# Splitting every table of a recommendation tower, and a new order of VectorE's, TensorE's and SP's work

## The chip, the cores and the metric

One core of one Trainium2 chip. The metric is the device time of one execution in microseconds (us), of which several runs are made; the median of three is the time of the kernel before. A profile is one further execution with the hardware profiler on.

## The reference, cut to what matters

```python
# 512 samples, 26 tables with rows of 128, ids [512, 26], dense [512, 128]
e = jnp.stack([tbl_0[ids[:, 0]], ..., tbl_25[ids[:, 25]]], axis=1)      # [512, 26, 128]
combined = jnp.concatenate([dense[:, None, :], e], axis=1)              # [512, 27, 128]
inter = jnp.einsum('bfd,bgd->bfg', combined, combined)                  # a 27x27 Gram matrix per sample
z = jnp.concatenate([dense, inter[:, iu, ju]], axis=1)                  # its 351 upper entries
h = jnp.concatenate([z, dense], axis=1)                                 # 607
h = relu(h @ W_top1 + b_top1)                                           # 512
h = relu(h @ W_top2 + b_top2)                                           # 256
y = h @ W_top3                                                          # 1
```

Eleven of the tables that have 1000 rows are called the one-hot tables below; the other 15 (12,500, 1250, 1000 or 125,000 rows) are gathered.

## The kernel before, in words

The 512 samples are four tiles of 128. `et` holds the 27 vectors of each sample, transposed, with the 128 dimensions on the partitions and 32 columns a sample.

**The table stage** fills `et` for all four tiles. A one-hot table is loaded whole (`raw`, 512 KB, line L308, five slots), its ids are loaded into all partitions (`ids_bc`, L293, 256 KB written, four slots), and its 1024 rows are worked on in eight chunks of 128. For each chunk VectorE compares ids with row numbers (`onehots`, L540: a 128x512 one-hot matrix, eight slots) and TensorE multiplies it with the chunk. A product in plain fp32 needs two half-steps at a slow pace (L380). Ten of the eleven tables are split instead: for each half of a table ScalarE rounds it to the fast format (`tab_hi`, L480), VectorE subtracts to get the rest (`tab_lo`, L527), and TensorE multiplies the one-hot with both parts (L387, L389). Table 0 alone is in `PLAIN` and is not split. Behind a table's eighth chunk its 128x512 result is copied from PSUM (banks 6 and 7 in turn) into `et` (L486 on ScalarE, L570 on VectorE). Chunk x is ("oh", x); half h is ("split", h); the copy is ("copy", table).

**The gathers** (L355) run on GpSimd beside that: one indirect DMA for each of 15 tables and each tile, 60 in all, in 16 groups of four, four, four and three. A group, once landed, is transposed by TensorE into bank 4 (L399) and copied into `et` by ScalarE or VectorE (L495, L574). `GROUP_BY` says which. Groups 0 to 3 belong to tile 0, groups 4 to 7 to tile 1, and so on; a group's slot among ten comes free with its transposes.

**The tail**, for each tile: `gram` (L419) makes the Gram matrices, 128 small products of 32x27, in eight pieces of 16 (each product is two half-steps in the trace); `evac` (L505, L584) moves one part of them from PSUM into `g_sb`, four parts of samples per tile, and `select` (L594) lays another part over it; `mlp1` (L436) is the first layer in four blocks, `relu` (L514) its activation, `bias2` and `mlp2` (L445, L453, L599) the second and third layers. A first-layer block of tile t waits for all four selections of that tile.

**What sets the order.** Every engine's order is written out by hand, in `PE_ORDER`, `ACT_ORDER` and `DVE_ORDER`; each engine does its list strictly in that order and waits on semaphores. SP's queue is in code order: it asks for a table's rows when the slot's former table is split, and for ids when their one-hots are made. Behind the last table come the halves of the dense weights, the first layer's weights in two loads of 512 KB (L311), the second layer's and the biases.

## Time and profile before

| | |
|---|---|
| runs of the kernel before | 119.10, 121.02, 122.32 us; median 121.02 |
| the profiled execution's own time | 119.07 us |
| its span, first to last instruction | 117.3 us |
| mean TensorE clock granted in the span | 0.956 of full |
| busy: TensorE, VectorE, ScalarE, GpSimd | 101.0, 75.9, 58.7, 72.3 us |
| DMA, mean over the span | 132 GB/s, 15.5 MB |

Busy time is the time in which an engine had an instruction in work; TensorE's products overlap each other, so their mean durations are longer than the pace at which they start. POOL is GpSimd, DVE is VectorE, ACT is ScalarE, PE is TensorE, PEld its weight loads. A chain of waits goes back from the last instruction to what released each one.

### The profile page before, as it was taken

To read this page: it belongs to the slowest core of one execution; us is meant where nothing else is said; L and a number is where in the kernel's file an instruction comes from. 1 tells how busy PE (TensorE), PEld (TensorE's weight loads), DVE (VectorE), ACT (ScalarE), POOL (GpSimd) and SP (SyncE) were. 2 spreads that over 40 slices of the span, in tenths; PEclk is the share of its full clock that TensorE was granted. 3 is DMA by queue.
4 is the path that set the end of the run, shared out by engine and by line. 5 is a ranking of instruction groups with operands and counts; after the bars stand their busy time and mean duration, and the time that the engine had idled before them with its cause. 6 is when DMAs were issued, how large, how long until landed. Compare 5 with 4: busy or idle time off the path is not lost.

```text
span 117.3 us, 3572 instructions
## 1 busy us (share of the span) xinstructions
PE 101.0 (86%) x1490; PEld 83.8 (71%) x1490; DVE 75.9 (65%) x191; ACT 58.7 (50%) x114; POOL 72.3 (62%) x68
## 2 busy tenths in 40 slices
PE   4979999995938999999969487498899999994991
PEld 4944588883817888788847276397899989992990
DVE  4299999999693899999963079635023851089001
ACT  7903596686653388642030046094739934284220
POOL 3778777787777777889977777777677300000000
PEclk9999999999995899999999869958999999999999
DMA  2899987598674649960013122213222100000000
GB/s 55 198 398 388 385 279 314 145 332 283 131 266 128 237 114 310 388 223 22 0 45 71 46 53 71 52 45 73 50 55 66 45 0 6 0 6 6 0 0 1
DMA packets 6688, 15.50 MB, mean 132 GB/s; under 512 B 1872, under 2 KB 2128, under 8 KB 6672
## 3 DMA queue, kind: packets, MB, share of 16 engines
q1 hardware_dynamic: 4752, 11.33, 28.8%
q0 software_dynamic: 1920, 3.94, 11.9%
q8 instruction: 12, 0.20, 0.7%
q14 instruction: 4, 0.03, 0.1%
HBM read 15.26 MB, written 0.00 MB: 130 GB/s over the span
## 4 chain that ended last, share of the span: by engine, by line
POOL 42%; PE 34%; issue 13%; DVE 4%; DMA 4%; DVEq 0%
POOL gathered L355 42%; PE acc L436 16%; PE acc L419 10%; PE acc L453 4%; PE acc L399 4%; DVE g_sb L594 3%; DMA gathered<-in_tbl,ids_i 2%; DMA ids_i<-in_ids 2%; DVE g_sb L584 1%; PE acc L445 1%; DVE acc L599 0%; DVEq L154 0%
## 5 line engine op out<-in xcount | busy, mean ns | idle before, releaser
L355 POOL DMA_INDIRECT gathered<-in_tbl,ids_i x60 | 71.3, 1189 | 19.3 <-issue 18.0
L540 DVE TENSOR_SCALAR onehot<-ids_bc,rowid 128x512 fp32r<-128x512 int32 x88 | 37.1, 482 | 4.8 <-PE acc L389 2.3
L387 PE MATMUL acc<-onehot,tab_hi 128*128 128x512 f32 x80 | 33.1, 414 | 0.0
L389 PE MATMUL acc<-onehot,tab_lo 128*128 128x512 f32 x80 | 32.0, 400 | 0.0
L594 DVE COPY_PREDICATED g_sb<-in_ring,acc 27x128 f32<-27x128 int32 x48 | 14.2, 296 | 10.9 <-ACT g_sb L505 10.2
L495 ACT ACTIVATE et<-acc 128x512 f32<-128x512 f32 (+1 forms) x12 | 12.7, 1056 | 14.0 <-PE acc L399 14.0
L505 ACT ACTIVATE g_sb<-acc 27x128 f32<-27x128 f32 x52 | 14.0, 269 | 9.5 <-PE acc L419 8.8
L387 PEld LDWEIGHTS acc<-onehot,tab_hi 128*128 128x128 f32 x80 | 15.6, 195 | 3.5 <-issue 0.2
L389 PEld LDWEIGHTS acc<-onehot,tab_lo 128*128 128x128 f32 x80 | 15.6, 195 | 3.3 <-issue 0.2
L436 PE MATMUL acc<-g_sb,w_sb 128*128 128x128 f32 x128 | 17.8, 284 | 0.0
L480 ACT ACTIVATE tab_hi<-raw 128x512 fp32r<-128x512 f32 x20 | 12.4, 643 | 10.0 <-DMA raw<-in_oh_tables 5.0
L419 PE MATMUL acc<-et 128*32 128x27 f32 x1024 | 14.1, 204 | 2.9 <-issue 2.5
L399 PE MATMUL acc<-ident,gathered 128*128 128x128 f32 x60 | 10.4, 294 | 7.2 <-DMA gathered<-in_tbl,ids_i 6.3
L436 PEld LDWEIGHTS acc<-g_sb,w_sb 128*128 128x128 f32 x128 | 16.4, 201 | 0.0
L419 PEld LDWEIGHTS acc<-et 128*32 128x32 f32 x1024 | 12.2, 120 | 5.4 <-issue 4.6
L486 ACT ACTIVATE et<-acc 128x512 f32<-128x512 f32 x10 | 11.3, 1127 | 8.2 <-PE acc L389 8.2
L399 PEld LDWEIGHTS acc<-ident,gathered 128*128 128x128 f32 x60 | 7.3, 148 | 9.2 <-issue 8.1
L527 DVE TENSOR_TENSOR tab_lo<-raw,tab_hi 128x512 fp32r<-128x512 f32 x20 | 13.0, 681 | 1.2 <-ACT tab_hi L480 1.1
L514 ACT ACTIVATE h1t_sb<-acc,b_sb 128x128 f32<-128x128 f32 x16 | 5.8, 367 | 10.3 <-PE acc L436 10.1
L436 PE MATMUL acc<-dense,w_sb 128*128 128x128 f32 x32 | 6.9, 297 | 1.6 <-DVE g_sb L594 1.6
L574 DVE COPY et<-acc 128x512 f32<-128x512 f32 (+1 forms) x4 | 4.1, 1014 | 5.9 <-PE acc L399 5.9
L380 PE MATMUL acc<-onehot,raw 128*128 128x512 f32 x16 | 7.3, 599 | 0.6 <-DMA raw<-in_oh_tables 0.6
(28 smaller groups left out, 52.0 us busy)
## 6 DMA issues: line engine op xcount, KB each, us to landing
raw<-in_oh_tables SPq DMA_DIRECT2D x11, 512.0 KB, 5.6
ids_bc<-in_ids_t SPq DMA_DIRECT2D x11, 256.0 KB, 4.7
w_sb<-in_w1g SPq DMA_DIRECT2D x2, 512.0 KB, 7.1
gathered<-in_tbl,ids_i POOLq DMA_INDIRECT x60, 4.2
w_sb<-in_w SPq DMA_DIRECT2D x1, 512.0 KB, 8.7
...
```

What stands on the lines that cost most here:

```text
L355: pool.indirect_dma_start(out=gathered[:, g % GATHER_SLOTS, a * DIM:(a + 1) * DIM], out_offset=None, in_=tables[s], in_offset=bass.Indirec ...
L387: nc.tensor.matmul(oh_bank(i), tab_hi[:, h % TAB_SLOTS, cc * DIM:(cc + 1) * DIM], rows, start=(c == 0), stop=False)
L389: last = nc.tensor.matmul(oh_bank(i), tab_lo[:, h % TAB_SLOTS, cc * DIM:(cc + 1) * DIM], rows, start=False, stop=(c == CHUNKS - 1))
L399: last = nc.tensor.transpose(bank(4)[:, a * P:(a + 1) * P], gathered[:, g % GATHER_SLOTS, a * DIM:(a + 1) * DIM], ident[:, :])
L419: last = nc.tensor.matmul(gram_dst(n, s, j), e, e[:, 0:F], start=True, stop=True)
L436: last = nc.tensor.matmul(h1_bank(c), w1_sb[:, k, c * P:(c + 1) * P], x, start=(n == 0), stop=(n == KT))
L480: nc.scalar.activation(tab_hi[:, h % TAB_SLOTS, :], raw[:, raw_slot(i), half * HALF:(half + 1) * HALF], ACT.Copy)\
L495: nc.scalar.activation(et_group(g), group_cols(g), ACT.Copy).then_inc(trans_copied["A"], 1)
L505: last = nc.scalar.activation(g_block(n, s, q), gram_block(n, s, SPAN + KT * q), ACT.Copy)
L527: nc.vector.tensor_tensor(tab_lo[:, h % TAB_SLOTS, :], raw[:, raw_slot(i), half * HALF:(half + 1) * HALF], f32(tab_hi[:, h % TAB_SLOTS, :] ...
L540: nc.vector.tensor_scalar(onehot[:, x % OH_SLOTS, :], ids_bc[:, i % IDS_SLOTS, :], rowid[:, c:c + 1], None, ALU.is_equal).then_inc(onehot_ ...
L594: last = nc.vector.copy_predicated(g_block(n, s, q), mask, gram_block(n, s, KT * q))
```

## The change

- Table 0 is split like the others (`PLAIN` is empty), so there are 22 halves for 20.
- VectorE's order in the table stage: one subtraction behind four one-hots throughout (the first behind five). Before, runs were between 1 and 21 one-hots long.
- TensorE's groups of transposes stand at other places among the chunks, and the order of the tail is another.
- The copies of groups 7, 8, 9, 14 and of table 9 go from VectorE to ScalarE, those of groups 10 and 12 from ScalarE to VectorE; three parts of evacuation change sides too.
- Gram 0 (tile 0) is computed with two samples in one product, 64x54, 64 products for 128; the blocks off the diagonal are not used. It takes PSUM banks 0 to 3. Gram 1 goes to banks 6 and 7, gram 2 to 0 and 1, gram 3 to 6 and 7; the first layer's results move from banks 6 and 7 to 2 and 3.
- The first layer's weights are loaded in four loads of 256 KB, one behind each of the tables 7 to 10; the dense features one table earlier.

```diff
-PLAIN = [0]
+PLAIN = []
...
-GRAM_BANKS = 4
-GRAM_WIDE = JOBS * QUAD // 512
-GRAM_PARTS = GRAM_BANKS // GRAM_WIDE
+
+WIDE = (0,)
+GRAM_BANKS = [(0, 4), (6, 8), (0, 2), (6, 8)]
...
-EVAC_BY = ["AVVA", "AAAA", "AAAA", "VAAA"]
-
-GROUP_BY = "AAAAAAAVVVAAAAVA"
-ONEHOT_BY = "AAAAAAAAAVA"
+EVAC_BY = ["AVAA", "AVVA", "AAAA", "VAAA"]
+
+GROUP_BY = "AAAAAAAAAAVAVAAA"
+ONEHOT_BY = "AAAAAAAAAAA"
...
-    ("oh", 47), ("oh", 48), ("oh", 49), ("oh", 50), ("oh", 51), ("oh", 52), ("oh", 53), ("oh", 54), ("oh", 55),
-    ("split", 13), ("split", 14), ("split", 15), ("split", 16), ("oh", 56), ("oh", 57), ("oh", 58), ("oh", 59),
...
+        def gram_dst2(n, h, j):
+            v = gram_bank(n)[2 * QUAD * h:2 * QUAD * (h + 1), 2 * QUAD * j:2 * QUAD * j + 2 * F]
+            return v.rearrange("p (s f) -> p s f", f=F)
+
...
+        def et_pair(x, h):
+            return et[:, (x * SPG + 2 * h) * QUAD:(x * SPG + 2 * h + 2) * QUAD]
...
-            v = gram_bank(n)[QUAD * s:QUAD * s + F, :].rearrange("p (j c) -> p c j", c=QUAD)
+            step, c = (2 * QUAD, s % 2 * F + c) if n in WIDE else (QUAD, c)
+            v = gram_bank(n)[QUAD * s:QUAD * s + F, 0:JOBS * step].rearrange("p (j c) -> p c j", c=step)
...
-            return bank(6 + c % 2)[:, 0:P]
+            return bank(2 + c % 2)[:, 0:P]
...
-            def load_w1(k0, k1):
-                sp.dma_start(w1_sb[:, k0:k1, :], w1g[:, k0:k1, :]).then_inc(w1_in, 16)
+            def load_w1(k):
+                if k < KT:
+                    sp.dma_start(w1_sb[:, k, :], w1g[:, k, :]).then_inc(w1_in, 16)
...
-                if r == 7:
+                if r == 6:
                     sp.dma_start(dense[:, :], dense_t).then_inc(dense_in, 16)
+                if r >= 7:
+
+                    load_w1(r - 7)
...
-            load_w1(0, 2)
-            load_w1(2, KT)
...
-                    for s in range(SPG):
+                    for h in range(SPG // 2 if n in WIDE else 0):
+                        e = et_pair(n * JOBS + j, h)
+                        last = nc.tensor.matmul(gram_dst2(n, h, j), e, e.rearrange("p (s f) -> p s f", f=QUAD)[:, :, 0:F],
+                                                start=True, stop=True)
+                    for s in range(0 if n in WIDE else SPG):
```

VectorE from one-hot 42 to the end of the table stage, before: `onehot` is a one-hot (L540), `tab_lo` a subtraction (L527).

```order
L540 TENSOR_SCALAR onehot<-ids_bc,rowid 128x512 x14
L527 TENSOR_TENSOR tab_lo<-raw,tab_hi 128x512 x4
L540 TENSOR_SCALAR onehot<-ids_bc,rowid 128x512 x21
L527 TENSOR_TENSOR tab_lo<-raw,tab_hi 128x512 x3
L540 TENSOR_SCALAR onehot<-ids_bc,rowid 128x512 x11
L565 TENSOR_TENSOR w_sb<-w_sb,raw 128x512
L570 COPY et<-acc 128x512
L574 COPY et<-acc 128x3x128
```

The end of the table stage now (one-hots are L558, subtractions L545); pairs like the first two rows reach back to its start:

```order
L558 TENSOR_SCALAR onehot<-ids_bc,rowid 128x512 x4
L545 TENSOR_TENSOR tab_lo<-raw,tab_hi 128x512
L558 TENSOR_SCALAR onehot<-ids_bc,rowid 128x512 x4
L545 TENSOR_TENSOR tab_lo<-raw,tab_hi 128x512
L558 TENSOR_SCALAR onehot<-ids_bc,rowid 128x512 x3
L583 TENSOR_TENSOR w_sb<-w_sb,raw 128x512
L602 COPY g_sb<-acc 27x4x32 x4
L612 COPY_PREDICATED g_sb<-in_ring,acc 27x4x32 x12
```

The runs of 14, 21 and 11 one-hots are cut into fours, with one subtraction between; VectorE's copies behind `w_sb` (the sum of the dense weights) are gone from here.

TensorE around group 9, before: `ident,gathered` is a group's transposes, `et` the Gram products, `b_bc` the bias.

```order
L445 MATMUL acc<-b_bc,ident 128x256
L399 MATMUL acc<-ident,gathered 128x128 x4
L419 MATMUL acc<-et 32x27 x80
L399 MATMUL acc<-ident,gathered 128x128 x4
L419 MATMUL acc<-et 32x27 x96
L399 MATMUL acc<-ident,gathered 128x128 x4
L419 MATMUL acc<-et 32x27 x64
L399 MATMUL acc<-ident,gathered 128x128 x3
L419 MATMUL acc<-et 32x27 x16
```

And now:

```order
L413 MATMUL acc<-ident,gathered 128x128 x4
L463 MATMUL acc<-b_bc,ident 128x256
L433 MATMUL acc<-et 64x54 x32
L413 MATMUL acc<-ident,gathered 128x128 x4
L433 MATMUL acc<-et 64x54 x32
L437 MATMUL acc<-et 32x27 x80
L413 MATMUL acc<-ident,gathered 128x128 x4
L437 MATMUL acc<-et 32x27 x32
L454 MATMUL acc<-dense,w_sb 128x128
L454 MATMUL acc<-g_sb,w_sb 128x128 x4
L413 MATMUL acc<-ident,gathered 128x128 x3
```

Group 9 stands behind four wide pieces instead of five narrow ones (32 wide products for 80), group 10 behind the rest of gram 0 and five pieces of gram 1, and the whole first layer of tile 0 stands ahead of gram 2.

## Rows read from the trace of the kernel before

**Rows 1.** The page's chain by line, and one piece of the chain (start, us, what).
```profile
POOL gathered L355 42%; PE acc L436 16%; PE acc L419 10%; PE acc L453 4%; PE acc L399 4%; DVE g_sb L594 3%; DMA gathered<-in_tbl,ids_i 2%; DMA ids_i<-in_ids 2%; DVE g_sb L584 1%; PE acc L445 1%; DVE acc L599 0%; DVEq L154 0%
...
63.75 2.50 DMA gathered<-in_tbl,ids_i
```

**Rows 2.** Windows of GpSimd's L355: stretch, length, busy (count), clock, DMA share, GB/s.
```profile
2.90:65.00 62.10, 50.51 (x38) 0.97 0.66 220
11.80:24.60 12.80, 10.06 (x9) 1.00 0.80 282
58.70:92.30 33.60, 25.59 (x27) 0.90 0.23 57
```

**Rows 3.** Timeline of GpSimd: start, us, what, idle before.
```profile
6.82 1.26 POOL L355 DMA_INDIRECT gathered<-in_tbl,ids_i  x1 [0.30 <-issue]
...
26.99 1.69 POOL L355 DMA_INDIRECT gathered<-in_tbl,ids_i  x1 [0.30 <-issue]
...
48.57 3.66 POOL L355 DMA_INDIRECT gathered<-in_tbl,ids_i  x1 [0.30 <-issue]
52.53 5.86 POOL L355 DMA_INDIRECT gathered<-in_tbl,ids_i  x1 [0.30 <-issue]
```

**Rows 4.** Timeline of VectorE in the table stage.
```profile
5.90 4.05 DVE L540 TENSOR_SCALAR onehot<-ids_bc,rowid 128x512 fp32r<-128x512 int32 x10 [2.04 <-DMA ids_bc<-in_ids_t]
...
43.67 8.43 DVE L540 TENSOR_SCALAR onehot<-ids_bc,rowid 128x512 fp32r<-128x512 int32 x21
52.03 1.88 DVE L527 TENSOR_TENSOR tab_lo<-raw,tab_hi 128x512 fp32r<-128x512 f32 x3
53.84 4.43 DVE L540 TENSOR_SCALAR onehot<-ids_bc,rowid 128x512 fp32r<-128x512 int32 x11
58.19 0.67 DVE L565 TENSOR_TENSOR w_sb<-w_sb,raw 128x512 f32<-128x512 f32 x1
```

**Rows 5.** Windows: stretch, length, busy PE, PEld, DVE, ACT, POOL, clock, DMA share, GB/s.
```profile
46.00:50.00 4.00, 4.00 (x21) 3.19 (x21) 4.00 (x11) 2.52 (x5) 3.39 (x3) 1.00 1.01 385
52.00:58.40 6.40, 6.40 (x31) 5.31 (x30) 6.40 (x16) 1.15 (x1) 6.09 (x2) 1.00 0.05 13
32.80:39.20 6.40, 4.07 (x14) 3.13 (x13) 4.13 (x11) 2.83 (x4) 4.94 (x5) 0.73 0.67 229
```

**Rows 6.** Waits between 24 and 40 us: total, times, longest.
```profile
PE acc L399 <- DMA gathered<-in_tbl,ids_i: 3.6, 2, 2.3
```

**Rows 7.** Prices of the table stage: timeline, window of L387, groups by line.
```profile
7.31 6.28 PE L380 MATMUL acc<-onehot,raw 128*128 128x512 f32 x14 [0.61 <-DMA raw<-in_oh_tables]
...
53.70:59.62 5.92, 5.07 (x14) 2.44 (x13) 1.00 0.04 11
...
L480 ACT ACTIVATE tab_hi<-raw 128x512 fp32r<-128x512 f32 x20 | 12.4, 643 | 10.0 <-DMA raw<-in_oh_tables 5.0
...
60.04 1.03 ACT L486 ACTIVATE et<-acc 128x512 f32<-128x512 f32 x1 [6.47 <-PE acc L389]
```

**Rows 8.** The tail: timelines of TensorE and VectorE, and pieces of the chain.
```profile
61.95 2.68 PE L419 MATMUL acc<-et 128*32 128x27 f32 x160
66.38 1.08 PE L399 MATMUL acc<-ident,gathered 128*128 128x128 f32 x4 [1.75 <-DMA gathered<-in_tbl,ids_i]
...
98.05 1.29 PE L419 MATMUL acc<-et 128*32 128x27 f32 x128
...
88.56 0.44 PE acc L399 x4
...
94.95 1.73 PE acc L453 x8
...
97.00 1.12 PE acc L436 x10
...
103.02 1.17 DVE L584 COPY g_sb<-acc 27x128 f32<-27x128 f32 x4 [5.78 <-PE acc L419]
104.22 3.73 DVE L594 COPY_PREDICATED g_sb<-in_ring,acc 27x128 f32<-27x128 int32 x12
```

More of the change, by code:

```diff
@@ L114 @@
 ACT_ORDER = [
-    ("zeros",), ("split", 0), ("split", 1), ("split", 2), ("split", 3), ("group", 0), ("split", 4), ("copy", 0),
-    ("split", 5), ("split", 6), ("group", 1), ("split", 7), ("copy", 1), ("split", 8), ("split", 9), ("copy", 2),
-    ("group", 2), ("split", 10), ("dense",), ("copy", 3), ("group", 3), ("split", 11), ("split", 12), ("split", 13),
-    ("copy", 4), ("group", 4), ("split", 14), ("split", 15), ("copy", 5), ("split", 16), ("group", 5), ("copy", 6),
-    ("split", 17), ("split", 18), ("group", 6), ("split", 19), ("copy", 7), ("copy", 8), ("copy", 10),
@@ L120 @@
-    ("evac", 0, 0), ("evac", 0, 3), ("group", 10), ("group", 11), ("evac", 1, 0), ("evac", 1, 1), ("relu", 0, 0),
-    ("evac", 1, 2), ("group", 12), ("evac", 1, 3), ("relu", 0, 1), ("relu", 0, 2), ("relu", 0, 3), ("evac", 2, 0),
-    ("relu", 1, 0), ("group", 13), ("evac", 2, 1), ("evac", 2, 2), ("relu", 1, 1), ("evac", 2, 3), ("relu", 1, 2),
-    ("relu", 1, 3), ("group", 15), ("relu", 2, 0), ("relu", 2, 1), ("relu", 2, 2), ("evac", 3, 1), ("evac", 3, 2),
-    ("relu", 2, 3), ("evac", 3, 3), ("relu", 3, 0), ("relu", 3, 1), ("relu", 3, 2), ("relu", 3, 3),
+    ("zeros",), ("split", 0), ("split", 1), ("split", 2), ("split", 3), ("split", 4), ("split", 5), ("copy", 0),
@@ new lines @@
+    ("group", 0), ("split", 6), ("split", 7), ("split", 8), ("copy", 1), ("split", 9), ("group", 1), ("split", 10),
+    ("split", 11), ("copy", 2), ("split", 12), ("group", 2), ("dense",), ("split", 13), ("copy", 3), ("split", 14),
+    ("group", 3), ("split", 15), ("copy", 4), ("split", 16), ("group", 4), ("split", 17), ("copy", 5),
+    ("split", 18), ("group", 5), ("copy", 6), ("split", 19), ("split", 20), ("copy", 7), ("split", 21),
+    ("group", 6), ("copy", 8), ("group", 7), ("copy", 9), ("copy", 10), ("group", 8), ("group", 9), ("evac", 0, 0),
@@ L146 @@
+    ("group", 10), ("evac", 1, 1), ("evac", 1, 2), ("select", 1, 0), ("select", 1, 1), ("group", 12),
+    ("select", 1, 2), ("mlp2", 0), ("select", 1, 3), ("select", 2, 0), ("select", 2, 1), ("select", 2, 2),
+    ("select", 2, 3), ("mlp2", 1), ("evac", 3, 0), ("select", 3, 0), ("select", 3, 1), ("select", 3, 2),
+    ("select", 3, 3), ("mlp2", 2), ("mlp2", 3),
 ]
@@ L334, in _ @@
             sp.wait_ge(y_out, 16)
-        W1_IN = 16 * 2
+        W1_IN = 16 * KT
         @block.gpsimd
```

37 lines of the change are left out of this document (20 added, 17 removed), and 46 rows, old and new, of tables (DVE_ORDER, PE_ORDER).

## The prediction

> **What bounds the kernel now.** The chain of waits came first [rows 1]. Its largest part, 42%, is GpSimd's line L355, the 60 gathers, then TensorE's L436, L419 and L453. In order of time it is a string of gathers up to 63.75 us; the 38th, issued there, lands at 66.25 and releases the transposes of group 9, the second group of tile 1. From there the chain runs on TensorE to the end. TensorE had been ready for them 1.75 us earlier [rows 8]. So there are two stages: up to 66.4 us GpSimd sets the time, with TensorE 1.75 behind it, and after it TensorE does, with the last gathers close.
>
> Next, what a gather costs. Free of VectorE's table work, 27 start in 33.6 us: 1.25 each, 0.95 busy and 0.30 between [rows 2]. The first 38 needed 62.1 us; at 1.25 they would have needed 47.5. So 14.6 us are lost while VectorE works on tables. Two gathers hold 7.6 of them: those of 48.57 and 52.53 took 3.66 and 5.86 us [rows 3]. Beside them on VectorE stand 21 one-hots without a break from 43.67, then three subtractions, then 11 one-hots [rows 4]. The first of the two ended at 52.23, 0.2 behind the first subtraction; the second at 58.39, 0.2 behind the last one-hot. DMA can't be the reason: its share from 52.0 to 58.4 was 0.05 [rows 5]. So a long run of one-hots starves GpSimd. Short runs do less: from 11.8 to 24.6 (one-hots in runs of 2 to 5, and the start of a longer one) nine gathers started in 12.8 us, 1.42 each [rows 2].
>
> The Trainium skill ("SBUF — State Buffer", Who interferes with whom) says that a VectorE operation in a 2-port mode, `tensor_scalar` among them, and a GpSimd operation lock each other out of a shared port for one whole instruction. By it alone a gather waits for one one-hot, 0.4 us; the rows with 3.66 and 5.86 disagree on size, for nine and more one-hots passed.
>
> Last, the table stage on the other engines. One-hots start every 0.396 us (11 in 53.84 to 58.19), subtractions every 0.602 (three in 52.03 to 53.84) [rows 4]. VectorE worked from 5.90 to 58.19 [rows 4], 52.3 us, of which its own work is 88 x 0.396 + 20 x 0.602 = 46.9; 5.4 are waits. TensorE lost 3.6 us at two groups whose gathers had not landed, and ran the stretch 35.6 to 39 partly at the lower clock level, 0.73 of full over 32.8 to 39.2 [rows 5, 6].
>
> **The change, part by part.**
> Table 0 split. Before, eight plain products of 0.86 us (14 of the 16 half-steps took 6.28 us, so 0.43 each) [rows 7], 6.9 us; now 16 products at 0.23 [rows 7], 3.7 us: TensorE saves 3.2. The start is later: the rows land at 7.31, ScalarE needs 0.6, VectorE another 0.7 [rows 7], so the first product is at 8.6 and not 7.31: +1.3. ScalarE and VectorE get two more operations each, 1.3 and 1.2 us.
>
> Table stage. VectorE's work becomes 88 x 0.396 + 22 x 0.602 = 48.1 us, from 5.90 to 54.0 without waits. TensorE's is 88 x 0.457 (two products; 13 chunks in 5.92 us [rows 7]) = 40.2 plus nine groups at 0.5 = 44.7, from 8.6 to 53.3. Per four chunks VectorE needs 2.19 and TensorE 1.83 plus 0.2 for groups, so VectorE leads. Of the 5.4 us of waits, the 3.6 behind late gathers should mostly go, since the groups stand later in TensorE's order (group 3 behind chunk 35, was 31; group 4 behind 46, was 41) and gathers come earlier. I keep 2.5: VectorE ends at 56.5, TensorE's chunks at 57.2 (59.8 before). Bounds: 54.6 with no wait, 60 if all stay.
>
> The alternation. Every run is now four one-hots (1.6 us) with a subtraction between, up to the end. For a gather's period this gives at best the free 1.25 and, if each gather passes only once per cycle of VectorE, 2.19. The nearest rows are the nine at 1.42, but their mix had more subtractions per one-hot than 1 in 4, and the worst of the short-run kind, 1.69 busy at 26.99 [rows 3], makes 1.99, so I take 1.48. The fourth gather starts at 6.82 as before [rows 3]; the 38th then 34 x 1.48 later, at 57.1 (63.75 before). It lands 2.5 later, at 59.6.
>
> Weights. Four loads of 256 KB now follow tables 7 to 10 on SP's queue instead of two of 512 KB behind all tables. Behind each stands the next table's ids and rows. A table then brings 768 + 256 KB and about three gathers of 64 KB in 4.4 us, 270 GB/s, where 46 to 50 us moved 385 [rows 5]; a table's rows are requested four tables ahead. I cost it at 0, under those slots; without them each load holds the next rows back by 256 KB at 385 GB/s, 0.7 us, 2.7 in all.
>
> Wide products. Gram 0 has 64 products of 64x54 for 128 of 32x27; each counts as two half-steps. Before group 9, 160 narrow ones took 2.68 us, 16.8 ns each; in gram 3, 128 took 1.29, 10.1 ns [rows 8]. Gram 0 is thus 4.3 us. The wide one has 128 half-steps. From below, at 10.1 ns: 1.3. From above: a half-step of a full product with 128 columns costs 0.112 (ten in 1.12) [rows 8]; 54/128 of it with no overlap of the two halves is 0.047: 6.0. With the halves overlapped it would be 3.0, at the pace of 16.8 it would be 2.2. I take 2.6: -1.7, ends -3.0 and +1.7. Half of it, 1.3, stands before group 9, where five narrow pieces stood with 2.68. The Trainium skill ("TensorEngine Tiling (Array Packing)", Instruction Overhead) has a matmul of 1 column take as long as one of 60; by that rule the wide gram is the 2.2, 0.4 under my sum.
>
> Group 9 then starts at the later of 59.6 (its gathers) and TensorE's own road: 57.2, the copy of table 10 (1.03, ScalarE) [rows 7], four wide pieces (1.3): 59.5. With 0.4 for the bias and hand-overs, 60.0 for 66.4: -6.4.
>
> The rest. From group 9 to the end of gram 3, 103.0 - 66.4 = 36.6 before. TensorE's work now, by the rows [rows 8]: five groups of four at 0.44 and two of three at 0.33, 2.9; half the wide gram 1.3; grams 1 and 2 at a middle pace of 15 ns, 7.7; gram 3 2.5; 11 blocks of the first layer at 1.12, 12.3; two second layers 3.5; one bias of four such half-steps' columns 0.4: 30.6. The same count for before (three narrow pieces of gram 0, 1.5) is 30.8, so 5.8 went in waits and at the lower clock level. Now I keep 3.8 of loss: GpSimd frees 22 x 1.25 = 27.5 behind the 38th gather, so the 60th starts at 84.6 and lands at 87.1, and TensorE, with 25.5 of that work ahead of it, reaches group 15 at 85.5 plus its losses: level. And gram 0, ending at 61.7, has its selections (0.93 each, behind evacuations of 1.12 to 1.17 [rows 8], one after another) done at 66.5, where TensorE stands at their first user, the first layer of tile 0, at 65.5. So 34.4, and gram 3 ends at 94.4. Bounds 32 and 37.
>
> Behind gram 3 nothing changes: 14.3 us to the span's end (103.0 to 117.3). Span 108.7. The profiled execution before was 119.07 for 117.3, so 110.5; the median of the runs is 1.95 above the profiled one, and I add half: **111.5 us**, against 121.02.
>
> **Rivals.**
> *The table stage, not the gathers, sets group 9 (0.17).* VectorE's 5.4 us of waits stay. For it: ScalarE also takes four copies that VectorE made, and splits wait behind copies in its order. Against: two of the waits came from late gathers. VectorE ends at 59.4, TensorE's chunks at 60.1, group 9 is at 62.9: 2.9 later, 114.4 us.
> *The alternation frees nothing net (0.09).* At a period of 1.75 the 38th gather starts where it did, since then 28.6 gathers fit into the time to 57 us and the rest follow at 1.25. For it: the gather of 26.99 took 1.69 beside two subtractions and four one-hots. With the tail's 2.1 us won it is 118.0, without them 120.1; I take 119.
> *Both kinds of operation hold GpSimd back (0.12), slower.* The gather of 52.53 had 1.3 us of subtractions ahead of the next one-hot, more than its 0.95, and did not finish in them. If a gather passes once in a VectorE cycle of 2.19, 23 start from 6.82 to 57, eleven more follow at 1.25, and the 38th is at 70.8, 7.0 later than before: group 9 at 73.3, span 122.0, time 124.8. It decides above a period of 1.75. Against: in 11.8 to 24.6 no gather took over 1.5. The same section of the Trainium skill supports this rival in part: two SBUF inputs (the subtraction has them) contend with a GpSimd operation that reads SBUF, and a gather reads its ids; it also says that descriptor writing needs the write side, which a subtraction leaves free. The end of the gather at 52.23, inside the subtractions, speaks for the second half.
> Dearer wide products (+3.4 on my sum) lie inside the first case.
>
> **How the numbers follow.** The forecast has 0.62; its own range is 107.5 (period 1.35, cheap wide gram, no waits) to 115. With the rivals 0.17, 0.09 and 0.12 the range 107 to 119 leaves out the slower case, part of the second rival and 0.03 at the low end. Within 2% (118.6 to 123.4, what the measurement can tell from no change) lie most of the second rival and a little of the third; faster takes forecast and first rival: 0.79, 0.10, 0.11.
>
> **What would show it.** Right: no gather over about 2 us; the 38th starts at 55.5 to 59; group 9 at 60 and gram 3's end near 94.4; TensorE's waits for gathers in the table stage well under 3.6. Wrong: gathers of 1.9 us in step with VectorE's cycle (third rival); VectorE ending at 59 or later (first); wide half-steps over 0.03 us each; ScalarE's splits waiting for raw rows (weights' loads); a new stretch at the lower clock level behind the later first product.

## Result and profile after

| | before | changed |
|---|---|---|
| median of the runs on the same chip | 120.56 us (119.1 to 122.32, 4 runs) | 123.16 us (122.25 to 125.03, 4 runs) |
| profiled execution | 119.07 us | 123.54 us |
| its span | 117.3 us | 121.7 us |

The ratio is 1.0325, 95% interval 1.0238 to 1.0412: the changed kernel is slower. Some executions of either kernel are a few per cent longer than its fastest, and every ratio here compares the faster ones alone, so it can differ from the ratio of two medians. The forecast of 111.5 us, the range of 107 to 119 and the sign were wrong. In the span 13.0 us are missing against the forecast of 108.7.

Two lines of the page of the changed kernel (the chain that ended last, by line; the gathers' group) answer to [rows 1]:

```profile
POOL gathered L369 27%; PE acc L454 12%; PE acc L401 7%; PE acc L403 7%; PE acc L437 6%; DVE g_sb L612 5%; DMA gathered<-in_tbl,ids_i 5%; PE acc L471 4%; PE acc L433 3%; PE acc L413 3%; ACT g_sb L523 2%; DVE g_sb L602 2%; DMA ids_i<-in_ids 
...
L369 POOL DMA_INDIRECT gathered<-in_tbl,ids_i x60 | 74.7, 1244 | 19.2 <-issue 18.0
```

The chain still begins with gathers, but their share has fallen from 42% to 27%: it leaves them at 42 us and follows TensorE from there, as the chain rows below show. The gathers did not get cheaper: 1244 ns each on the mean, where the mean was 1189 before (71.3 us for 60). The timeline of GpSimd (start, us, what, idle before) shows where:

```profile
6.75 1.28 POOL L369 DMA_INDIRECT gathered<-in_tbl,ids_i  x1 [0.30 <-issue]
8.33 1.14 POOL L369 DMA_INDIRECT gathered<-in_tbl,ids_i  x1 [0.30 <-issue]
9.78 1.88 POOL L369 DMA_INDIRECT gathered<-in_tbl,ids_i  x1 [0.30 <-issue]
11.96 1.88 POOL L369 DMA_INDIRECT gathered<-in_tbl,ids_i  x1 [0.30 <-issue]
...
37.30 2.48 POOL L369 DMA_INDIRECT gathered<-in_tbl,ids_i  x1 [0.30 <-issue]
...
42.27 1.88 POOL L369 DMA_INDIRECT gathered<-in_tbl,ids_i  x1 [0.30 <-issue]
44.45 0.94 POOL L369 DMA_INDIRECT gathered<-in_tbl,ids_i  x1 [0.30 <-issue]
...
58.73 1.88 POOL L369 DMA_INDIRECT gathered<-in_tbl,ids_i  x1 [0.30 <-issue]
...
66.98 0.94 POOL L369 DMA_INDIRECT gathered<-in_tbl,ids_i  x1 [0.30 <-issue]
```

And the timeline of VectorE (L558 is the one-hots, L545 the subtractions):

```profile
8.48 1.67 DVE L558 TENSOR_SCALAR onehot<-ids_bc,rowid 128x512 fp32r<-128x512 int32 x4
10.06 0.68 DVE L545 TENSOR_TENSOR tab_lo<-raw,tab_hi 128x512 fp32r<-128x512 f32 x1
10.67 1.67 DVE L558 TENSOR_SCALAR onehot<-ids_bc,rowid 128x512 fp32r<-128x512 int32 x4
...
37.58 1.28 DVE L545 TENSOR_TENSOR tab_lo<-raw,tab_hi 128x512 fp32r<-128x512 f32 x2
...
50.54 0.49 DVE L558 TENSOR_SCALAR onehot<-ids_bc,rowid 128x512 fp32r<-128x512 int32 x1 [6.51 <-PE acc L403]
...
57.43 1.66 DVE L558 TENSOR_SCALAR onehot<-ids_bc,rowid 128x512 fp32r<-128x512 int32 x4
59.02 0.68 DVE L545 TENSOR_TENSOR tab_lo<-raw,tab_hi 128x512 fp32r<-128x512 f32 x1
59.62 1.67 DVE L558 TENSOR_SCALAR onehot<-ids_bc,rowid 128x512 fp32r<-128x512 int32 x4
...
65.18 0.68 DVE L583 TENSOR_TENSOR w_sb<-w_sb,raw 128x512 f32<-128x512 f32 x1
```

What to see in these two: VectorE's cycle is four one-hots and one subtraction, 8.48 to 10.67, 2.19 us. The gathers of 9.78, 11.96 and 58.73 take 1.88, and with the 0.30 between them they start every 2.18: one gather in each cycle. Thirteen gathers of the table stage took 1.88, and two more 2.67 (at 14.15) and 2.48 (at 37.30). The phase is the same in each of the fifteen. The run from 57.43 has its one-hots at 57.43, 57.83, 58.22 and 58.62 by the stride of 0.396; the gather of 58.73 starts 0.1 into the last of them, stays through the subtraction of 59.02 and ends at 60.61, 0.2 behind the start of the third one-hot of the next run (59.62 + 0.79 = 60.41). A gather that starts inside a subtraction, as that of 8.33, takes 1.09 to 1.14. The one of 2.48 shows what the subtraction adds: the order has one subtraction behind four one-hots except in one place, behind one-hot 52, where two stand together (37.58). The gather of 37.30 passed both and took 0.60 more than 1.88, one subtraction. Each of VectorE's unbroken stretches began with gathers of 1.0 to 1.4 before they fell in step, so over these stretches the mean period was 1.8 to 2.1. Between 44.0 and 50.5 VectorE stood, and the gathers took 0.94 at once (44.45).

The 38th gather, issued at 63.75 before and forecast for 57.1, starts at 66.98. Yet it was not what group 9's transposes waited for. The chain in order of time (start, us, what) around 42 us:

```profile
42.27 6.16 DMA gathered<-in_tbl,ids_i
...
48.56 1.08 PE acc L413 x4
49.65 0.43 PE acc L401
```

The last gather of group 5, issued at 42.27, ran 1.88 on GpSimd and landed 6.16 behind its issue, at 48.43. TensorE, whose order has this group behind chunk 54, had nothing else to do. Two lines of the waits (us in total, times, longest) and windows (length, busy of PE, PEld, DVE, ACT and POOL with counts, clock, DMA share, GB/s):

```profile
PE acc L413 <- DMA gathered<-in_tbl,ids_i: 10.2, 3, 6.7
DVE onehot L558 <- PE acc L403: 10.2, 4, 6.5
```

```profile
44.00:46.00 2.00, 0.00 (x0) 0.00 (x0) 0.03 (x1) 0.00 (x0) 1.39 (x3) 1.00 0.99 377
46.00:48.00 2.00, 0.00 (x0) 0.00 (x0) 0.00 (x0) 0.00 (x0) 1.59 (x2) 0.65 0.88 287
...
50.00:52.00 2.00, 2.00 (x6) 1.52 (x5) 1.02 (x2) 2.00 (x3) 1.54 (x2) 0.50 0.18 41
```

TensorE did nothing from 41.9 to 48.56; VectorE, eight one-hots ahead, ran out of slots at 44.0 and lost 6.51 us of its total of 10.2. The granted clock was 0.65 in 46 to 48 us, while TensorE still stood, and 0.50, the 1.2 GHz level, when it worked again: the products from 49.65 to 53.5 took 0.43 each instead of 0.23, some 1.8 us more for the nine in the chain. VectorE's one-hots and subtractions ended at 65.18 instead of the forecast 56.5 (the sum of the dense weights, which the forecast left out, follows): own work 48.1 as forecast, 10.2 of waits instead of 2.5, and 1.0 in one-hots that ran longer.

Last, the timeline of TensorE in the tail (L403 is the last chunk, L433 the wide products, L413 transposes of groups, L437 narrow products, L454 the first layer):

```profile
66.93 0.40 PE L403 MATMUL acc<-onehot,tab_lo 128*128 128x512 f32 x1
...
68.66 2.08 PE L433 MATMUL acc<-et 128*64 128x54 f32 x64 [0.47 <-ACT et L504]
70.67 0.66 PE L413 MATMUL acc<-ident,gathered 128*128 128x128 f32 x4
...
77.29 0.59 PE L437 MATMUL acc<-et 128*32 128x27 f32 x45 [0.76 <-issue]
78.49 0.46 PE L454 MATMUL acc<-dense,w_sb 128*128 128x128 f32 x2 [0.61 <-DVE g_sb L612]
...
91.27 0.26 PE L437 MATMUL acc<-et 128*32 128x27 f32 x7 [1.32 <-issue]
...
95.35 0.49 PE L454 MATMUL acc<-dense,w_sb 128*128 128x128 f32 x2 [0.57 <-ACT h1t_sb L532]
...
106.38 1.06 PE L437 MATMUL acc<-et 128*32 128x27 f32 x101 [0.50 <-issue]
```

The last chunk starts at 66.93, where the prediction had its end at 57.2. The wide products (two halves of 2.08, from 68.66 and 71.26) wait 0.47 for the copy of table 10, and group 9's transposes start at 70.67 with no wait of their own: TensorE's own road was the later, by some 1.2 us if the 38th gather took the 2.50 of [rows 1] from 66.98 to land. From group 9 to the end of gram 3 at 107.4 it is 36.7 us, against 36.6 before [rows 8] and 34.4 forecast. So the 13.0 us are 10.7 in the table stage and 2.3 in the tail.

### The profile page after: what moved, and what is told of

It is laid out like the page before. It is cut to its first block, busy times and chain, and to the rows that moved or that the text cites. A ratio compares the mean times of both kernels' runs of the same rounds, so it can differ in the third digit from the quotient of the medians.

```text
span 121.7 us, 3323 instructions
## 1 busy us (share of the span) xinstructions
PE 99.4 (82%) x1362; PEld 83.1 (68%) x1362; DVE 74.9 (62%) x194; ACT 62.1 (51%) x115; POOL 75.7 (62%) x68
## 4 chain that ended last, share of the span: by engine, by line
PE 43%; POOL 27%; issue 10%; DVE 7%; DMA 6%; ACT 4%; DVEq 0%
POOL gathered L369 27%; PE acc L454 12%; PE acc L401 7%; PE acc L403 7%; PE acc L437 6%; DVE g_sb L612 5%; DMA gathered<-in_tbl,ids_i 5%; PE acc L471 4%; PE acc L433 3%; PE acc L413 3%; ACT g_sb L523 2%; DVE g_sb L602 2%; DMA ids_i<-in_ids 1%; ACT et L513 1%; ACT et L504 1%
## 5 line engine op out<-in xcount | busy, mean ns | idle before, releaser
L369 POOL DMA_INDIRECT gathered<-in_tbl,ids_i x60 | 74.7, 1244 | 19.2 <-issue 18.0
L558 DVE TENSOR_SCALAR onehot<-ids_bc,rowid 128x512 fp32r<-128x512 int32 x88 | 37.6, 482 | 12.2 <-PE acc L403 10.2
L401 PE MATMUL acc<-onehot,tab_hi 128*128 128x512 f32 x88 | 37.1, 422 | 1.8 <-DVE tab_lo L545 1.6
L403 PE MATMUL acc<-onehot,tab_lo 128*128 128x512 f32 x88 | 35.5, 404 | 0.0
L513 ACT ACTIVATE et<-acc 128x512 f32<-128x512 f32 (+1 forms) x14 | 14.6, 1040 | 18.5 <-PE acc L413 18.3
L401 PEld LDWEIGHTS acc<-onehot,tab_hi 128*128 128x128 f32 x88 | 17.3, 196 | 7.9 <-DVE tab_lo L545 3.3
L403 PEld LDWEIGHTS acc<-onehot,tab_lo 128*128 128x128 f32 x88 | 17.3, 196 | 3.2
L413 PE MATMUL acc<-ident,gathered 128*128 128x128 f32 x60 | 9.9, 287 | 10.2 <-DMA gathered<-in_tbl,ids_i 10.2
L454 PE MATMUL acc<-g_sb,w_sb 128*128 128x128 f32 x128 | 16.9, 275 | 0.0
L602 DVE COPY g_sb<-acc 27x128 f32<-27x128 f32 x16 | 4.5, 284 | 18.8 <-PE acc L437 11.0
L413 PEld LDWEIGHTS acc<-ident,gathered 128*128 128x128 f32 x60 | 7.2, 146 | 12.5 <-issue 11.6
L454 PEld LDWEIGHTS acc<-g_sb,w_sb 128*128 128x128 f32 x128 | 15.6, 192 | 0.0
L545 DVE TENSOR_TENSOR tab_lo<-raw,tab_hi 128x512 fp32r<-128x512 f32 x22 | 14.9, 682 | 0.0
L437 PE MATMUL acc<-et 128*32 128x27 f32 x768 | 10.1, 195 | 3.0 <-issue 2.6
L437 PEld LDWEIGHTS acc<-et 128*32 128x32 f32 x768 | 8.4, 109 | 4.9 <-issue 4.3
L454 PE MATMUL acc<-dense,w_sb 128*128 128x128 f32 x32 | 6.7, 290 | 2.9 <-DVE g_sb L612 2.2
L454 PEld LDWEIGHTS acc<-dense,w_sb 128*128 128x128 f32 x32 | 5.1, 190 | 3.9 <-DVE g_sb L612 2.0
```

Source lines behind the costliest of these rows:

```text
L369: pool.indirect_dma_start(out=gathered[:, g % GATHER_SLOTS, a * DIM:(a + 1) * DIM], out_offset=None, in_=tables[s], in_offset=bass.Indirec ...
L401: nc.tensor.matmul(oh_bank(i), tab_hi[:, h % TAB_SLOTS, cc * DIM:(cc + 1) * DIM], rows, start=(c == 0), stop=False)
L403: last = nc.tensor.matmul(oh_bank(i), tab_lo[:, h % TAB_SLOTS, cc * DIM:(cc + 1) * DIM], rows, start=False, stop=(c == CHUNKS - 1))
L413: last = nc.tensor.transpose(bank(4)[:, a * P:(a + 1) * P], gathered[:, g % GATHER_SLOTS, a * DIM:(a + 1) * DIM], ident[:, :])
L437: last = nc.tensor.matmul(gram_dst(n, s, j), e, e[:, 0:F], start=True, stop=True)
L454: last = nc.tensor.matmul(h1_bank(c), w1_sb[:, k, c * P:(c + 1) * P], x, start=(n == 0), stop=(n == KT))
```

## Experiments

Each was timed beside the kernel before on its own chip: 119.74 (7 runs) for the first four, 119.44 (8 runs) for the fifth to eighth, 120.31 (25 runs) for the last four.

**1. The alternation alone.** The kernel before with its 20 subtractions each set behind four one-hots (thirteen at the start, and two subtractions together in one place); nothing else changed. The edit, cut:

```diff
-    ("oh", 9), ("oh", 10), ("split", 0), ("split", 1), ("oh", 11), ("oh", 12), ("oh", 13), ("split", 2),
...
+    ("oh", 9), ("oh", 10), ("oh", 11), ("oh", 12), ("split", 0), ("oh", 13), ("oh", 14), ("oh", 15), ("oh", 16),
+    ("split", 1), ("oh", 17), ("oh", 18), ("oh", 19), ("oh", 20), ("split", 2), ("oh", 21), ("oh", 22), ("oh", 23),
```

> The kernel before with one part of the change alone: VectorE alternates four one-hots and one subtraction (20 subtractions, table 0 still unsplit). Theory A (the cycle of four one-hots and one subtraction lets a gather through once per cycle): many gathers of 1.88 us busy, 2.18 between starts; the 38th gather starts at 65 to 69 us (63.75 before), ratio to before 1.01 to 1.05. Theory B (the later first product, the loads of weights or the order of TensorE make the loss): gathers at 1.25 to 1.45, ratio 0.96 to 1.00.

Measured: 122.65 us (5 runs), ratio 1.0293 (1.0088 to 1.0499). The profile is that of the longest of the five runs, 125.89. Eight gathers took 1.88 and one 2.68; TensorE waited 8.4 us for gathers (longest 5.6), against 6.3 (longest 2.3) in the kernel before; the last chunk ran at 66.9. The 38th gather started at 62.93, a little earlier than before, so the loss came by the late groups in the table stage and not by the 38th. The alternation by itself makes the kernel slower, by an amount that agrees with the whole change's, though the interval reaches from 0.9 to 5%.

**2. The change without the alternation.** The changed kernel with before's uneven runs, all 22 subtractions kept:

```diff
-    ("oh", 8), ("split", 1), ("oh", 9), ("oh", 10), ("oh", 11), ("oh", 12), ("split", 2), ("oh", 13), ("oh", 14),
...
+    ("oh", 8), ("split", 1), ("oh", 9), ("oh", 10), ("split", 2), ("split", 3), ("oh", 11), ("oh", 12), ("oh", 13),
```

> The changed kernel with the uneven runs of one-hots of the kernel before on VectorE (22 subtractions, all else as changed). Theory A: hardly any gather at 1.88 us, but two to four long ones (3 to 6 us) in the long runs; TensorE waits for gathers in the table stage 3 to 5 us instead of 10.2; span 116 to 119, ratio to before 0.97 to 1.00. Theory B: the loss stays, ratio 1.02 to 1.04.

Measured: 119.91 us (117.09 to 121.11, 4 runs), not told apart from before; no ratio was formed. One gather of 1.88, one of 2.49 and one of 4.06, 38th at 62.31, last chunk at 59.88, waits for gathers 7.1 us in five, 4.9 of them in the table stage for the 3 to 5 of theory A. Together with the first run: what makes the change slow is the alternation, and the rest of the change is about level with the kernel before.

**3. Weights behind the tables.** The changed kernel with its four loads of the first layer's weights behind all tables and rows:

```diff
-                if r >= 7:
-
-                    load_w1(r - 7)
...
+            for k in range(KT):
+                load_w1(k)
```

> The changed kernel with the four loads of the first layer's weights behind all tables, as before. Theory C (the earlier loads delay the landing of gathers and of tables): the gather of 42.27 us lands within 3.5 us and not 6, TensorE's 6.7 us wait at group 5 falls under 3, ratio 0.98 to 1.00. Theory A: the loads at 40 to 47 us only grow, group 5 waits 6 to 9 us, ratio 1.03 to 1.05.

Measured: 122.21 us (4 runs), ratio 1.0161 (0.995 to 1.0371); seven gathers of 1.88, four longer, waits for gathers 9.1 us, longest 4.9. The interval holds both no effect and the whole loss: inconclusive. The long wait got shorter (6.7 to 4.9) but did not go, between the under 3 of theory C and the 6 to 9 of theory A.

**4. Narrow products in tile 0.**

```diff
-WIDE = (0,)
+WIDE = ()
```

> The changed kernel with gram 0 in 128 narrow products instead of 64 wide ones. The wide ones took 2.08 us for 64 half-steps twice, 4.1 us in all, where narrow ones take 2.4 to 4.3. If the wide products cost nothing (prediction's term was -1.7), the time stays within 1 us of the changed kernel's, ratio 1.02 to 1.04; if they cost up to 1.7, ratio 1.01 to 1.02.

Measured: 125.78 us (4 runs), ratio 1.0548 (1.0293 to 1.0803). TensorE's timeline of this run, first half of gram 0:

```profile
67.00 1.82 PE L437 MATMUL acc<-et 128*32 128x27 f32 x128 [0.46 <-ACT et L504]
```

The ratio lies above both cases of the expectation. Gram 3 ended at 109.0, so the grams' stretch was 42.0 us against 38.7 (68.66 to 107.4) in the changed kernel: 3.3 more without wide products. Windows of the two stretches, this run's first and the changed kernel's second (length, busy of the five engines, clock, DMA share, GB/s):

```profile
67.00:109.00 42.00, 35.77 (x1178) 32.19 (x1178) 17.21 (x54) 19.05 (x53) 20.41 (x22) 0.92 0.15 39
68.66:107.40 38.74, 34.38 (x1051) 31.16 (x1051) 17.22 (x54) 19.07 (x53) 20.33 (x22) 1.00 0.17 42
```

The 3.3 are not the products' own time at full clock: the first half of the narrow ones took 1.82, the wide ones of the same half 2.08. TensorE stood for issue 5.7 us in five places ahead of narrow products here, and 2.6 in three in the changed kernel, which is 3.1 more; it was busy 1.4 longer, at a clock of 0.92 for 1.00; and it did without the changed kernel's 1.2 of waits for a selection and for ScalarE. These are two single profiles, and whether the clock fell because of the gaps is not shown.

**5. One-hots without subtractions.** The 22 subtractions are left out, and each chunk multiplies the high part twice instead of the high and the low part, so the low parts of the tables are missing from the output. TensorE's work is the same.

```diff
-                pe.wait_ge(tab_lo_ready, h + 1)
+                pe.wait_ge(tab_hi_ready, h + 1)
...
-                last = nc.tensor.matmul(oh_bank(i), tab_lo[:, h % TAB_SLOTS, cc * DIM:(cc + 1) * DIM], rows,
+                last = nc.tensor.matmul(oh_bank(i), tab_hi[:, h % TAB_SLOTS, cc * DIM:(cc + 1) * DIM], rows,
```

> The changed kernel without the subtractions (the low parts are left out; TensorE multiplies the high part twice, so its work is the same): VectorE's table stage is 88 one-hots in one run, 35 us where TensorE does not hold it. Theory D (only one-hots hold a gather, a subtraction lets it through): without subtractions most gathers of the stage wait, several over 3 us, the 38th starts at 60 us or later. Theory E (what costs is the cycle: a gather that meets a subtraction first and then one-hots loses 0.9 us; a run alone costs one boundary of 0.33): no gather of 1.88; gathers of 1.28, 1.58 between starts, beside a few long ones.

Measured: a single run, 113.89 us, span 112.1. Timelines of GpSimd and of VectorE:

```profile
5.62 1.27 POOL L365 DMA_INDIRECT gathered<-in_tbl,ids_i  x1 [0.31 <-issue]
7.20 1.28 POOL L365 DMA_INDIRECT gathered<-in_tbl,ids_i  x1 [0.30 <-issue]
```

```profile
5.50 7.04 DVE L554 TENSOR_SCALAR onehot<-ids_bc,rowid 128x512 fp32r<-128x512 int32 x17 [1.58 <-DMA ids_bc<-in_ids_t]
```

In 17 one-hots without a break the gathers took 1.27 to 1.31, one every 1.58, which is four strides of 0.396: four one-hots for one gather. No gather of this run took over 1.31. VectorE later stood often for slots, so this is not one long run as in [rows 4]; but a run of one-hots alone does not make a gather of 3.66 or 5.86 in every case, and no run here shows what does.

**6. One-hots with two inputs.** The same work by another instruction, two inputs as the subtraction has:

```diff
-                nc.vector.tensor_scalar(onehot[:, x % OH_SLOTS, :], ids_bc[:, i % IDS_SLOTS, :],
-                                        rowid[:, c:c + 1], None, ALU.is_equal).then_inc(onehot_ready, 1)
+                nc.vector.tensor_tensor(onehot[:, x % OH_SLOTS, :], ids_bc[:, i % IDS_SLOTS, :],
+                                        rowid[:, c:c + 1].to_broadcast([P, OH_COLS]), ALU.is_equal)\
+                  .then_inc(onehot_ready, 1)
```

> The changed kernel with each one-hot made by the two-input operation (tensor_tensor with the row numbers repeated), the kind and the pace of the subtractions, so VectorE's stage is 110 x 0.60 = 66 us. Theory D: nothing holds the gathers: all at 0.94 to 1.1 us, 1.25 to 1.3 between starts, the 38th starts at 49 to 52 us, TensorE never waits for a gather, span 118 to 125 since VectorE now sets the stage (it ends at 72). Theory F (both kinds hold a gather, the third rival of the prediction): gathers of 1.3 to 1.9 us remain through the stage and the 38th starts after 60.

Measured: a single run, 132.07 us, span 130.3, over the expected 118 to 125. Timelines of GpSimd and VectorE:

```profile
8.20 0.94 POOL L369 DMA_INDIRECT gathered<-in_tbl,ids_i  x1 [0.30 <-issue]
...
49.45 0.94 POOL L369 DMA_INDIRECT gathered<-in_tbl,ids_i  x1 [0.30 <-issue]
```

```profile
9.45 2.58 DVE L558 TENSOR_TENSOR onehot<-ids_bc,rowid 128x512 fp32r<-128x512 int32 x4
```

Every gather from 8.20 on took 0.94 or 0.95, although VectorE worked without a break with two-input operations and the one-hots cost 0.62 each; the 38th started at 49.45. TensorE's longer span is VectorE's (last one-hot at 74). So a two-input operation never held a gather, and only the one-hots in their first form did. The third rival's reason, that both kinds hold GpSimd back, falls, although its rhythm came true. The rule of the Trainium skill ("SBUF — State Buffer", Who interferes with whom) that two SBUF inputs contend with a GpSimd operation that reads SBUF does not show in these gathers; its other rule, the lock by 2-port operations, agrees with where the holding is.

**7. Eight one-hots, two subtractions.** The same mix in longer runs:

```diff
...
+    ("oh", 28), ("oh", 29), ("oh", 30), ("oh", 31), ("oh", 32), ("split", 8), ("split", 9), ("oh", 33), ("oh", 34),
+    ("oh", 35), ("oh", 36), ("oh", 37), ("oh", 38), ("oh", 39), ("oh", 40), ("split", 10), ("split", 11), ("oh", 41),
```

> The changed kernel with eight one-hots and two subtractions in turn (same counts, cycle 4.37 us). Theory E: of about three gathers in a cycle one loses 0.9 us: mean 1.45 to 1.6 between starts, the 38th at 57 to 62, ratio to before 0.97 to 1.00. Theory D: one gather a cycle held 1 to 2 us by the longer run, mean about 1.7, ratio 1.00 to 1.03.

Measured: 123.82 us (4 runs), ratio 1.0309 (1.0205 to 1.0414). Theory E's period of 1.45 to 1.6 did not come. The 38th gather started at 64.03, a mean of 1.68 from the fourth at 6.77, so the mean and the ratio are those of theory D. GpSimd's timeline, beside eight one-hots from 16.26 and two subtractions:

```profile
17.56 2.07 POOL L368 DMA_INDIRECT gathered<-in_tbl,ids_i  x1 [0.30 <-issue]
19.94 1.69 POOL L368 DMA_INDIRECT gathered<-in_tbl,ids_i  x1 [0.30 <-issue]
```

VectorE's cycle is now 4.37 (8 x 0.396 + 2 x 0.602), and two gathers fill it: 2.07 + 0.30 + 1.69 + 0.30 = 4.36. Where this holds (13.2 to 21.9 and 30.3 to 39 us) the period is again 2.18. So a single subtraction behind four one-hots is not needed for it; the gathers fall into step with a cycle of which their own time and pause make a whole part. But here the step was also lost: from 54.2 to 65.6 us, with VectorE unbroken, eight gathers started 1.63 apart.

**8. Groups later in TensorE's order.** Groups 1 to 7 stand 6 to 12 chunks later, ScalarE's copies with them:

```diff
-    ("oh", 41), ("oh", 42), ("oh", 43), ("oh", 44), ("oh", 45), ("oh", 46), ("group", 4), ("oh", 47), ("oh", 48),
...
+    ("oh", 50), ("oh", 51), ("oh", 52), ("oh", 53), ("oh", 54), ("oh", 55), ("oh", 56), ("group", 4), ("oh", 57),
```

> The changed kernel with groups 1 to 7 of transposes 6 to 12 chunks later in the orders of TensorE and ScalarE (VectorE's alternation kept). If the loss comes only through TensorE standing at a late group and holding VectorE, the table stage ends at 58 to 60 us for 66.9 and the time falls to 117 to 119. If GpSimd's supply is the limit, VectorE then runs unbroken to 56 and the gathers keep 2.18: about 27 have started by 57, the 38th starts at 67 to 71 and the time stays at 121 to 125.

Measured: 124.72 us (4 runs), ratio 1.04 (1.0306 to 1.0494). TensorE's timeline:

```profile
65.42 1.09 PE L413 MATMUL acc<-ident,gathered 128*128 128x128 f32 x4 [4.42 <-DMA gathered<-in_tbl,ids_i]
...
67.29 3.67 PE L433 MATMUL acc<-et 128*64 128x54 f32 x64
```

The second case of the expectation came. The table stage now ended at 59.7, 7 us earlier, but VectorE, no longer stopped, held GpSimd back longer: nine gathers of 1.88, five longer, and the 38th at 67.82. TensorE stood 4.42 before group 8, the clock fell again (3.67 for the wide products that take 2.08 elsewhere), and the gram began at 67.3. So the order of the groups only chooses where the time is waited; the supply of gathers is the limit.

**9. Three and five one-hots in turn.** If the loss comes from gathers that fall in step with VectorE's cycle (a lock, in what follows), another run length breaks it, with the same work and the same cycle of 4.37 for two subtractions. From the third subtraction on:

```diff
+    ("oh", 8), ("split", 1), ("oh", 9), ("oh", 10), ("oh", 11), ("split", 2), ("oh", 12), ("oh", 13), ("oh", 14),
+    ("oh", 15), ("oh", 16), ("split", 3), ("oh", 17), ("oh", 18), ("oh", 19), ("split", 4), ("oh", 20), ("oh", 21),
```

> The changed kernel with runs of three and five one-hots in turn for four and four behind one-hot 8, one subtraction behind each (same counts, mean cycle 2.18 us). Theory E (rule from e5 to e7: a gather that starts under a one-hot waits for its end, and for the subtraction too where that comes next; 0.64 us later it needs the end of a one-hot again, and finishes 0.2 behind that): the phase can't lock; gathers at 1.09 to 1.28, about 1.46 between starts, none or a few at 1.88, the 38th at 56 to 60, TensorE's waits for gathers in the table stage under 4 us, time 115 to 119, ratio to before 0.96 to 0.99. Theory G (one gather per VectorE cycle on average whatever the run lengths): mean 2.18 while VectorE is unbroken, the 38th at 64 to 68, time 121 to 124.

Measured: 118.56 us (115.01 to 120.1, 12 runs), span 113.2 in the profile, which is that of the fastest run, 115.01. Timelines of GpSimd, VectorE and, in the tail, TensorE:

```profile
18.16 1.19 POOL L368 DMA_INDIRECT gathered<-in_tbl,ids_i  x1 [0.30 <-issue]
19.66 1.18 POOL L368 DMA_INDIRECT gathered<-in_tbl,ids_i  x1 [0.30 <-issue]
21.14 1.09 POOL L368 DMA_INDIRECT gathered<-in_tbl,ids_i  x1 [0.31 <-issue]
...
58.89 0.95 POOL L368 DMA_INDIRECT gathered<-in_tbl,ids_i  x1 [0.30 <-issue]
```

```profile
16.86 2.06 DVE L557 TENSOR_SCALAR onehot<-ids_bc,rowid 128x512 fp32r<-128x512 int32 x5
18.85 0.68 DVE L544 TENSOR_TENSOR tab_lo<-raw,tab_hi 128x512 fp32r<-128x512 f32 x1
19.45 1.27 DVE L557 TENSOR_SCALAR onehot<-ids_bc,rowid 128x512 fp32r<-128x512 int32 x3
```

```profile
67.66 0.63 PE L412 MATMUL acc<-ident,gathered 128*128 128x128 f32 x4 [1.32 <-DMA gathered<-in_tbl,ids_i]
```

Now three gathers fill the 4.37: 1.19 + 1.18 + 1.09 and three pauses of 0.30. The gather of 18.16 starts in the same place as the bad ones, 0.1 into a one-hot (18.05), but that is the fourth of five: the gather meets the start of one more one-hot before the subtraction and ends at 19.35, inside that subtraction. Only the gather of 9.81, behind the first run of four, took 1.88. The 38th started at 58.89: 34 gathers from 6.87, a period of 1.53, where the prediction had 1.48. VectorE's table work ended at 55.8 (forecast 56.5) and the last product of the last chunk started at 57.7 (forecast for its end 57.2). TensorE waited 2.9 us for gathers in the table stage, under the 4 of theory E. The span's 4.5 us over the forecast are 1.5 at group 9 (61.55 for 60.0) and 2.9 in the tail (37.3 for 34.4, to the end of gram 3 at 98.9), where TensorE again waited for gathers, 1.32 and 0.77.

**10. Six and two one-hots.**

```diff
+    ("oh", 8), ("split", 1), ("oh", 9), ("oh", 10), ("oh", 11), ("oh", 12), ("oh", 13), ("oh", 14), ("split", 2),
+    ("oh", 15), ("oh", 16), ("split", 3), ("oh", 17), ("oh", 18), ("oh", 19), ("oh", 20), ("oh", 21), ("oh", 22),
```

> The same with runs of six and two in turn. Theory E: again 1.09 to 1.28, the 38th at 56 to 60, ratio 0.96 to 0.99; single long gathers are possible in the runs of six. Theory G: as in the changed kernel, ratio 1.02 to 1.04.

Measured: 120.03 us (10 runs), ratio 1.0113 (1.0049 to 1.0178), outside both theories' ratios. Most gathers took 0.94 to 1.46, three 1.79 and one 1.88; the 38th started at 59.62, near that of three and five, but the last chunk ran at 63.4. That is not the gathers' doing: TensorE waited for none in this profile. But VectorE, about once for each pair of runs, waited half a microsecond for a free slot (nine times, 4.6 us), and TensorE stood 6.7 us in nine places ahead of a chunk's first product. So another uneven order breaks the lock as well, and it costs something of its own, which no further run took apart.

**11. Three and five, weights behind the tables.** The edit of experiment 3 on the kernel of experiment 9:

```diff
-                    load_w1(r - 7)
...
+            for k in range(KT):
+                load_w1(k)
```

> Runs of three and five and the weights' loads behind all tables (e9 and e3 together). If the earlier loads delay gathers' landing (theory C, left unclear by e3), TensorE's waits in the table stage fall by another 1 to 2 us and the time is 1 to 2 us under e9's; if not, it is e9's within 1 us or above it, since the loads then crowd 42 to 50 us.

Measured: 119.25 us (117.05 to 119.94, 4 runs). Three gathers of 1.88, two longer, the 38th at 60.14; TensorE stood once 5.1 us for a group in the table stage, so runs of three and five do not rule out a long wait. No gain: moving the weights beside the tables costs nothing that these runs can show.

**12. The changed kernel again**, unedited, beside the last three.

> The changed kernel unaltered, beside the three others on the same chip: ratio to before 1.02 to 1.04, gathers of 1.88 us in rows.

Measured: 123.36 us (122.13 to 123.91, 4 runs), ratio 1.0311 (1.0191 to 1.0432); eleven gathers of 1.88 and the 38th at 66.95. The loss repeats. All twelve runs of three and five on the same chip (the highest 120.1) lie below all four of this one, so it beats the changed kernel. Its median is also below that of the kernel before, 118.56 to 120.31, and its two fastest runs, 115.01 and 115.39, lie below all 25 of that kernel, but the other ten overlap them and no ratio was formed: that it is faster than the kernel before is likely and not shown.

## Why the prediction was wrong

**The step that failed is the alternation**, "so I take 1.48". Once the gathers were in step with VectorE, the period was 2.18; over the stage, from 6.75 to 66.98 for 34 gathers, 1.77, and it was that low mainly because VectorE stood 10.2 us, which left GpSimd free and broke the step. The prediction had this end of its range in words, "if each gather passes only once per cycle of VectorE, 2.19", and gave it 0.12. It chose by a mean over a stretch of uneven runs, nine gathers at 1.42 [rows 2], and by one row of 1.69 [rows 3], which it called the worst of its kind. Just behind the window stands a worse one (GpSimd and VectorE in the kernel before):

```profile
24.61 2.07 POOL L355 DMA_INDIRECT gathered<-in_tbl,ids_i  x1 [0.30 <-issue]
...
23.32 3.25 DVE L540 TENSOR_SCALAR onehot<-ids_bc,rowid 128x512 fp32r<-128x512 int32 x8
```

It started 0.1 into the fourth of eight one-hots, with two subtractions behind them, and the gather of 1.69 came next: the same pair, 2.07 and 1.69, that experiment 7 has in rows. A mean over unequal runs says nothing of equal ones: in unequal runs a bad phase is left again (experiments 2, 9, 10), in equal ones each gather tends to meet the phase of the one before it (changed kernel, 12, and in part 7). Taking the even run for the best case was the error in kind, for it has the fewest phases. In three-and-five the same mix gave 1.53.

**The third rival** had the rhythm, the place and nearly the time (124.8 for a profiled 123.54). It put the 38th gather at 70.8 and it came at 66.98, since it left out that a late group stops TensorE, TensorE stops VectorE, and VectorE's stop frees GpSimd. Its reason did not hold (experiment 6).

**Waits of the table stage.** I kept 2.5 us and argued that later places in TensorE's order and earlier gathers would take the rest. VectorE had 10.2, and TensorE waited 10.2 for gathers. This is the same error once more, since its premise was the period: with the period near 1.5 (experiment 9) VectorE's end came at 55.8 for 56.5. The first rival, that the table stage and not the 38th gather sets group 9, holds in the sense that TensorE's road was later; but its cause was late gathers, and its 114.4 us were far off.

**The clock.** The prediction watched for a low stretch behind the first product; the granted clock was 1.00 from 6 to 24 us. The low stretch came at 46 to 54 us, from within the 6.67 us of idle TensorE on.

**Table 0 split.** The first product came at 8.62, forecast 8.6. VectorE's own work was 48.1, as forecast.

**Weights at 0.** (The rate of 270 GB/s is a slip: the 1216 KB of that sum in 4.4 us are 283, with no effect on it.) The last gather of the group that TensorE waited 6.67 for landed 4.3 us after it had left GpSimd, while DMA moved 377 GB/s (44 to 46 us), which looks like a price. But the last of the four moved loads was asked for well before it (SP's queue in the changed kernel):

```profile
36.48 0.43 SPq L322 DMA_DIRECT2D w_sb<-in_w1g  x1
```

These loads landed 4.6 to 5.2 us behind their start, so this one was in by about 41.7, and the gather started at 42.27. What filled the queues then were the loads behind the last table, which the change did not move: the dense halves, the second layer's weights and the biases, asked for from 40.45 to 42.94 and landing after 5 to 7 us. The kernel before asks for them at the same time (41.55 to 45.37), with the first layer's weights between. So the moved loads had no part in this landing, and experiments 3 and 11, with late weights, were not faster by anything measurable: the 0 stands as far as these runs can tell. But the 6.67 are not all late gathers. With the 2.50 of [rows 1] in place of 6.16 the wait would have been some 3.0, an estimate; the rest fits a late group that met this burst of loads. The prediction had no term for it, and no run moved these loads away.

**Wide products.** The term was mis-sized: two halves of 2.08 are 4.16, 32.5 ns for each half-step, where I took 2.6 in all, inside the bounds of 1.3 and 6.0. By their busy time they save nothing. The forecast took the Trainium skill's rule ("TensorEngine Tiling (Array Packing)", Instruction Overhead) for a rule of pace, by which the wide gram is 2.2, and that did not come: each wide one took 65 ns of the stretch and a narrow one 28, 2.3 times as much. The rule itself speaks of the latency of one matmul, and there the trace of the changed kernel agrees roughly, for its records of one half-step last 223 ns wide and 195 narrow on the mean, overlapping. The saving came where I had not looked, mostly in issue gaps (experiment 4), and it was larger than forecast, 3.3 for 1.7, part of it at a lower clock. Why the narrow order of experiment 4 has more such gaps than the kernel before is open.

**The tail.** Forecast 34.4, measured 36.7, and 37.3 in experiment 9, so this miss does not depend on the alternation. I had kept 3.8 us of loss, and it came: the rows above show 0.76, 1.32 and 0.50 for issue, 0.61 for a selection and 0.57 for ScalarE in the changed kernel, 3.8 in all. What is over is mostly work: TensorE was busy 32.4 us from 70.67 to 107.4, where my sum had 30.6; 0.8 of it is half of the wide products' 1.6. Behind gram 3 the 14.3 us stayed, as forecast. (Group 9 is the second group of tile 2, not of tile 1; the forecast's times go by its place in TensorE's order and don't hang on that.)

**What would show it.** Of the signs named ahead, "gathers of 1.9 us in step with VectorE's cycle" and "wide half-steps over 0.03 us each" both came, and told the two errors at a glance.
